# Attention stage of a two-layer block: features on partitions, weight chunks as the stationary operand, 512 tokens moving, scores one batch at a time

## What was changed

The stage is rewritten. Its activations stay with features on partitions. 80 chunks of 128 weight columns (12 of the three projections and 8 of Wo, for each of four groups of 512 tokens) are read from DRAM in a layout that the host prepares, through three buffers; ScalarE casts the high part and GpSimd subtracts the low part in place. A chunk is the stationary operand, and 512 tokens move. The scores are taken for one batch in four matmuls of 256 columns; the softmax of a batch is 128 x 1024, and sums and normalises the probabilities ahead of their transposes. The product with the values gives the head outputs with features on partitions. The residual is read from a transposed copy of x that the host prepares. The code is unrolled over the 32 batches ("turns"), with a list that says which chunk stands in which turn.

```diff
+def attention_order():
+    start = [("mix", 0, f) for f in range(KC)]
+    for j in range(12):
+        start.append(("qkv", 0, j))
+        if 4 <= j:
+            start.append(("mix", 1, j - 4))
+        if j in (5, 7):
+            start.append(("v", 0, (j - 5) // 2))
+    turns = []
+    for gr in range(NTB):
+        first, second = [[] for _ in range(KC)], [[] for _ in range(KC)]
+        chunks = [("qkv", gr + 1, j) for j in range(12)] if gr + 1 < NTB else []
+        out = [("wo", gr - 1, j) for j in range(KC)] if gr else []
+        if gr == 0:
+            first[0] = chunks[0:2]
+            counts = (2, 2, 2, 1, 1, 1, 1)
+            at = 2
+        elif gr + 1 < NTB:
+            mix = [("mix", gr + 1, f) for f in range(KC)]
+            first[0] = mix[0:1]
+            second[0] = mix[1:2]
+            for j in range(3):
+                second[0] += [out[j], mix[j + 2]]
+            for j in range(3, 6):
+                first[1] += [out[j], mix[j + 2]]
+            first[1] += out[6:]
+            second[1] = chunks[0:1]
+            counts = (0, 2, 2, 2, 2, 2, 1)
+            at = 1
+        else:
+            second[0] = out[0:1]
+            for u in range(1, KC):
+                first[u] = out[u:u + 1]
+            counts, at = (), 0
+        for u, n in enumerate(counts):
+            first[u + 1] += chunks[at:at + min(n, 1)]
+            second[u + 1] += chunks[at + 1:at + n]
+            at += n
...
+        NW, NR, GU, C = 3, 3, KC, KC
...
+        wr = sb("wr", [P, NW, C, P])
+        wl = nc.alloc_sbuf_tensor_at("attn_wl", [P, NW, C, P], F32R, offset=nc.sbuf_base - 4 * NW * C * P)
+        acts = [[sb(f"act{s}{part}", [P, C, TB], F32R) for part in "hl"] for s in range(2)]
...
+        q = sb("q", [P, 2, 2, GU, GRP, SEQ])
+        kT = sb("kT", [P, 2, 2, TB])
+        kblk = sb("kblk", [P, 3, 2, GRP, SEQ])
+        vT = sb("vT", [P, 2, TB + SEQ])
+        vblk = sb("vblk", [P, 2, GU, 4, 2 * HD])
+        prob = sb("prob", [P, 2, 4 * GRP, SEQ])
+        probT = sb("probT", [P, 2, 2, TB])
+        top = sb("top", [P, 2, 4 * GRP])
...
+        pj_ps = ps("pj_ps", [P, 3, TB])
         s_ps = ps("s_ps", [P, 2, TB])
-        pv_ps = ps("pv_ps", [P, GRP, HD + 1])
-        tr_ps = ps("tr_ps", [P, 2, TB])
...
+            def load_w(n):
+                kind, gr, j = WEIGHT[n]
+                sp.dma_start(wr[:, n % NW, :, :], g["attn_w"][j + (12 if kind == "wo" else 0)]).then_inc(w_in[n % NW], 16)
...
+            def low_w(n):
+                pool.wait_ge(w_hi, n + 1)
+                nc.gpsimd.tensor_tensor(wl[:, n % NW, :, :], wr[:, n % NW, :, :], wh[:, n % NW, :, :].bitcast(F32), ALU.subtract).then_inc(w_lo, 1)
...
+            def high_w(n):
+                act.wait_ge(w_in[n % NW], 16 * (n // NW + 1))
+                if n >= NW:
+                    act.wait_ge(pj_full, BANK[WEIGHT[n - NW]] + 1)
+                nc.scalar.copy(wh[:, n % NW, :, :], wr[:, n % NW, :, :]).then_inc(w_hi, 1)
...
+            def exponent(u):
+                act.wait_ge(sub_done, u + 1)
+                nc.scalar.activation(prob[:, u % 2, :, :], prob[:, u % 2, :, :], ACT.Exp, scale=HD ** -0.5).then_inc(exp_done, 1)
+            def turned(u):
+                act.wait_ge(t_full, TURNED["t", u] + 1)
+                if u >= 2:
+                    act.wait_ge(pv_full, u - 1)
+                nc.scalar.copy(probT[:, u % 2, :, :], t_ps[:, :, :]).then_inc(t_out, 1)
+            def context_high(u):
+                act.wait_ge(pv_full, u + 1)
+                b = u % GU
+                nc.scalar.copy(context(u // GU)[0][:, :, b * SEQ:(b + 1) * SEQ], pv_ps[:, :].rearrange("p (c n) -> p c n", n=SEQ)).then_inc(ctx_hi, 1)
...
+            def rope(w):
+                _, gr, j = w
+                n = BANK[w]
+                dst = cols(kT[:, gr % 2, j, :]) if j < 2 else q[:, gr % 2, (j - 4) // 4, :, (j - 4) % 4, :]
+                r = rot[:, roped(gr, j) % 2, :]
+                dve.wait_ge(pj_full, n + 1)
+                if roped(gr, j) > 2:
+                    dve.wait_ge(rope_done, roped(gr, j) - 2)
+                nc.vector.stream_shuffle(r, pj_ps[:, n % 3, :], [(d + HD // 2) % HD for d in range(HD)]).then_inc(chain, 1)
+                link.n += 1
+                tt(dst, cols(pj_ps[:, n % 3, :]), table("cos"), ALU.mult).then_inc(pj_out, 1)
+                dve.wait_ge(chain, link.n)
+                link(tt(cols(r), cols(r), table("sin"), ALU.mult))
+                tt(dst, dst, cols(r), ALU.add).then_inc(rope_done, 1)
...
+            def softmax(u):
+                pr = prob[:, u % 2, :, :]
+                dve.wait_ge(s_full, 2 * u + 2)
+                if u >= 2:
+                    dve.wait_ge(t_full, TURNED["t", u - 2] + 1)
+                tt(pr, s_ps[:, :, :].rearrange("p a (n k) -> p (a n) k", k=SEQ), cst(g, "causal")[:, None, :].to_broadcast([P, 4 * GRP, SEQ]),
+                   ALU.add).then_inc(s_read, 1)
+                dve.wait_ge(s_read, u + 1)
+                link(nc.vector.tensor_reduce(top[:, u % 2, :], pr, AX, ALU.max))
+                tt(pr, pr, top[:, u % 2, :, None].to_broadcast([P, 4 * GRP, SEQ]), ALU.subtract).then_inc(sub_done, 1)
+                dve.wait_ge(exp_done, u + 1)
+                link(nc.vector.tensor_reduce(den[:, u % 2, :], pr, AX, ALU.add))
+                link(nc.vector.reciprocal(den[:, u % 2, :], den[:, u % 2, :]))
+                tt(pr, pr, den[:, u % 2, :, None].to_broadcast([P, 4 * GRP, SEQ]), ALU.mult).then_inc(p_done, 1)
+            def context_low(u):
+                high, low = context(u // GU)
+                b = u % GU
+                dve.wait_ge(ctx_hi, u + 1)
+                tt(low[:, :, b * SEQ:(b + 1) * SEQ], pv_ps[:, :].rearrange("p (c n) -> p c n", n=SEQ),
+                   high[:, :, b * SEQ:(b + 1) * SEQ].bitcast(F32), ALU.subtract).then_inc(ctx_lo, 1)
...
+            def product(w):
+                kind, gr, j = w
+                n, s = BANK[w], WAT[w] % NW
+                bank_free(n)
+                if kind == "qkv":
+                    high, low = tokens(gr)
+                    pe.wait_ge(*emptied(BANK["mix", gr, C - 1]))
+                else:
+                    high, low = context(gr)
+                    pe.wait_ge(ctx_lo, GU * (gr + 1))
+                pe.wait_ge(w_lo, WAT[w] + 1)
+                for k in range(C):
+                    for i, (a, b) in enumerate(((wh[:, s, k, :], high), (wh[:, s, k, :], low), (wl[:, s, k, :], high))):
+                        m = nc.tensor.matmul(pj_ps[:, n % 3, :], a, b[:, k, :], start=k + i == 0, stop=k == C - 1 and i == 2)
+                m.then_inc(pj_full, 1)
...
+            def scores(u):
+                gr, b = u // GU, u % GU
+                if u:
+                    pe.wait_ge(s_read, u)
+                for kc in range(2):
+                    pe.wait_ge(k_blocked, 2 * u + kc + 1)
+                    pe.wait_ge(rope_done, roped(gr, 7 + 4 * kc))
+                    for c in range(2):
+                        m = nc.tensor.matmul(s_ps[:, kc, 256 * c:256 * c + 256], q[:, gr % 2, kc, b, 2 * c:2 * c + 2, :].rearrange("p m t -> p (m t)"),
+                                             kblk[:, u % 3, kc, :, :].rearrange("p i k -> p (i k)"), start=True, stop=True)
+                    m.then_inc(s_full, 1)
+            def turn(u):
+                pe.wait_ge(p_done, u + 1)
+                pe.wait_ge(t_out, TURNED["t", u])
+                flat = prob[:, u % 2, :, :].rearrange("p n k -> p (n k)")
+                for kc in range(2):
+                    for c in range(2):
+                        for r in range(2):
+                            at = 512 * kc + 256 * c + P * r
+                            m = nc.tensor.transpose(t_ps[:, kc, 256 * r + P * c:256 * r + P * c + P], flat[:, at:at + P], ident)
+                m.then_inc(t_full, 1)
+            def weighted(u):
+                gr, b = u // GU, u % GU
+                pe.wait_ge(t_out, TURNED["t", u] + 1)
+                if u:
+                    pe.wait_ge(ctx_lo, u)
+                for kc in range(2):
+                    for r in range(2):
+                        m = nc.tensor.matmul(pv_ps[SEQ * r:SEQ * r + SEQ, 256 * kc:256 * kc + 256], vblk[:, gr % 2, b, 2 * kc + r, :],
+                                             probT[:, u % 2, kc, 256 * r:256 * r + 256], start=True, stop=True)
+                m.then_inc(pv_full, 1)
...
+            for u, (a, b) in enumerate(turns):
+                if u:
+                    turn(u - 1)
+                scores(u)
+                work(a)
+                if u:
+                    weighted(u - 1)
+                work(b)
+            turn(BATCH - 1)
+            weighted(BATCH - 1)
+            work(end)
...
+def attention_layout(inputs):
+    x, wq, wk, wv, wo = (np.asarray(inputs[n]) for n in ("x", "L0_attn_Wq", "L0_attn_Wk", "L0_attn_Wv", "L0_attn_Wo"))
+    kv = [m.reshape(D, 2, P) for m in (wk, wv)]
```

(263 more changed lines are left out.)

343 lines of the change are left out of this document (86 added, 257 removed), and 2 rows, old and new, of the table NAMES.

## The program it belongs to

```python
# x: (32, 64, 1024); 32 heads of 32 features, 8 key/value heads, float32
x = x + attn(einsum('bct,bcd->bdt', x, weights[subjects]), Wq, Wk, Wv, Wo)
# attn: q, k, v projections; rotary on q and k; softmax(q k^T / sqrt(32), causal, inside a batch) v; @ Wo
x = x + L0_ffn(L0_cond2(x))        # mixture of experts, then a clustered dense layer
x = x + L1_attn(L1_cond(x))        # SwiGLU, then a masked dense layer
x = x + L1_ffn(L1_cond2(x))        # a long convolution, then a dense layer with experts
```

## Baseline

| | before |
|---|---|
| median of three runs | 3658.39 us |
| the profiled execution, own time | 3657.76 us |
| its span in the profile | 3656.2 us |
| PE busy in the span | 3504.5 us (96%) |
| DVE / ACT / POOL busy | 1873.1 / 865.3 / 610.2 us |
| last matmul record of the attention stage starts | 889.41 us |
| first matmul of the next stage starts | 900.92 us |

### One profiled run, no edit

The page is one execution under the profiler, slowest core; times in us unless marked ns, Lnnn a source line. Parts: engine busy times, 40 slices in busy tenths (PEclk is TensorE's granted clock), DMA queues, the critical chain, the costliest instruction groups (busy, mean ns, idle before and its releaser), DMA issues. The chain is left out here.

```text
span 3656.2 us, 48453 instructions
## 1 busy us (share of the span) xinstructions
PE 3504.5 (96%) x18249; PEld 2940.8 (80%) x18249; DVE 1873.1 (51%) x2838; ACT 865.3 (24%) x1242; POOL 610.2 (17%) x468
## 2 busy tenths in 40 slices
PE   6999999998899979999999999999999968999999
PEld 5777777775788868888888788888888756889999
DVE  5656665663333245555555655555555576342222
ACT  3333333333210031212212332122212222330000
POOL 1111111110240031111111241111111334000000
PEclk9999999998999989999999989999999879999999
DMA  3110010102661152222222442222222232343332
GB/s 133 34 35 30 23 35 29 35 24 99 239 189 67 67 150 74 70 66 75 71 70 65 121 151 65 70 66 72 70 70 76 63 151 88 95 150 99 110 116 70
DMA packets 250529, 309.15 MB, mean 85 GB/s; under 512 B 70212, under 2 KB 186052, under 8 KB 247876
## 3 DMA queue, kind: packets, MB, share of 16 engines
q1 hardware_dynamic: 246308, 284.22, 25.3%
q0 software_dynamic: 4128, 23.60, 2.1%
HBM read 273.91 MB, written 57.44 MB: 91 GB/s over the span
## 5 line engine op out<-in xcount | busy, mean ns | idle before, releaser
L1400 DVE TENSOR_TENSOR swiglu_y_acc<-swiglu_y_acc,swiglu_d_ps 128x512 f32<-128x512 f32 x704 | 478.7, 686 | 570.7 <-PE swiglu_d_ps L1507 547.3
L1505 PE MATMUL swiglu_gu_ps<-swiglu_xh,swiglu_wts 128*128 128x512 f32 (+1 forms) x1504 | 572.7, 383 | 23.9 <-DVE swiglu_xl L1382 23.5
L1507 PE MATMUL swiglu_gu_ps<-swiglu_xh,swiglu_wts 128*128 128x512 f32 (+1 forms) x1504 | 566.6, 379 | 0.0
L1506 PE MATMUL swiglu_gu_ps<-swiglu_xl,swiglu_wts 128*128 128x512 f32 (+1 forms) x1504 | 566.4, 379 | 0.0
L1172 POOL TENSOR_TENSOR swiglu_wts<-swiglu_raws,swiglu_wts 32x1024 fp32r<-32x1024 f32 x88 | 218.0, 2477 | 1079.5 <-ACT swiglu_wts L1246 1079.5
L1505 PEld LDWEIGHTS swiglu_gu_ps<-swiglu_xh,swiglu_wts 128*128 128x128 f32 (+1 forms) x1504 | 279.8, 186 | 76.8 <-POOL swiglu_wts L1178 13.6
L1507 PEld LDWEIGHTS swiglu_gu_ps<-swiglu_xh,swiglu_wts 128*128 128x128 f32 (+1 forms) x1504 | 280.0, 186 | 57.5
L1506 PEld LDWEIGHTS swiglu_gu_ps<-swiglu_xl,swiglu_wts 128*128 128x128 f32 (+1 forms) x1504 | 280.4, 186 | 50.7 <-issue 0.2
L1505 PE MATMUL swiglu_d_ps<-swiglu_ph,swiglu_wts 128*128 128x512 f32 x672 | 270.4, 402 | 7.1 <-DVE swiglu_y_acc L1400 7.1
L1507 PE MATMUL swiglu_d_ps<-swiglu_ph,swiglu_wts 128*128 128x512 f32 x672 | 263.3, 392 | 0.0
L1506 PE MATMUL swiglu_d_ps<-swiglu_pl,swiglu_wts 128*128 128x512 f32 x672 | 262.3, 390 | 0.0
(11 more groups left out here) (374 smaller groups left out, 6735.9 us busy)
## 6 DMA issues: line engine op xcount, KB each, us to landing
swiglu_raws<-in_WguT SPq DMA_DIRECT2D x86, 512.0 KB, 3.6
swiglu_raws<-own_lora_b SPq DMA_DIRECT2D x264, 128.0 KB, 3.6
conv_toep<-krev SPq DMA_DIRECT2D x32, 1024.0 KB, 5.5
swiglu_raws<-in_WdT SPq DMA_DIRECT2D x44, 512.0 KB, 3.6
moe_x<-own_x SPq DMA_DIRECT2D x8, 2048.0 KB, 12.3
own_lora_b<-in_lora POOLq DMA_DIRECT2D x32, 352.0 KB, 3.1
attn_probT<-in_x SPq DMA_DIRECT2D x16, 512.0 KB, 3.2
attn_prob<-in_x SPq DMA_DIRECT2D x16, 512.0 KB, 3.3
```

The costliest lines, as they stand in the source:

```text
L1400: tt(y, y, d_ps[:, bank, :], ALU.add).then_inc(added, 1)
L1505: mm(out, wh, rh, start=start, stop=False)
L1506: mm(out, wh, rl, start=False, stop=False)
L1507: return mm(out, wl, rh, start=False, stop=stop)
```

## On the chip

New time over old: 0.9551, so faster.

The kernel after the change takes 3494.92 us in the median, against 3658.86 us before: the ratio is 0.9551, 95% interval 0.9532 to 0.957, so it is faster by 4.5%, about 164 us.

A forecast was written before the change was run, and what follows sets the result against it. Attention was taken as TensorE-bound: 227 us less work plus 15 at the start, minus 40 for stretched turns, 10 for the clock and a few for the tail, about 185 us less, so 3473 us, range 3435 to 3525.

The forecast's parts named there:

- That TensorE bounds the stage: Attention stage: TensorE bounds it throughout, busy 547.93 of 556.00 us in its loop, at a granted clock of 0.99.
- How much work goes: TensorE in attention: scores, values and transposes shrink by 7.1 us a batch, 227 us for 32; projections keep their cost.
- The kinds that the forecast named: Scores, probability transposes (saving 1.1 us a batch), values, and transposes of queries, keys, head outputs and result (about 1.8).
- Scores were to save 1.8 us a batch: Scores per batch: from half of eight matmuls at about 0.9 us (3.6) to four of 256 columns (about 1.8).
- The matmuls with the values: Per batch: 16 matmuls at about 0.26 us (4.2) become four of 256 columns (about 1.8).
- The chunks themselves: Projections: 1920 matmuls of 512 columns stay, three starting 0.70 us apart from the next three; 448 us either way.
- The start: Start of the attention stage: gains about 15 us, as the first product no longer waits for resident weights.
- The turns with one chunk: Thirteen or so turns need 10.3 us of PE, softmax chain about 13: stretched about 3 each, 40 us; lower clock may take 10.
- a hint or a lump: Softmax turns: GpSimd's new subtractions may slow DVE (926 ns per 512); a lower clock in stretched turns may take 10 us.
- The way to a slower kernel: Every turn a DVE and GpSimd chain over 25 us, weight buffers late behind in-place subtraction: 3720 us in all; chance 0.03.

## Looking back

### Why the prediction was right, and which of its terms were off

The change rewrites the attention stage: features on partitions, weight chunks as the stationary operand, scores inside one batch. The kernel went from 3658.9 to 3494.9 us, 164 us less; forecast were 185 us less, 3473 us, with a range of 3435 to 3525. The main cause is less work for TensorE inside the attention, in a stage that TensorE bounds: added up by distances between starts, its work there fell from 854 to 632 us, and 58 us of that came back as idle time.

- **That TensorE bounds the stage.** It was busy for 98% of the old loop, and that reading held. In the old kernel, with half of the scores' columns, half of the probability transposes and half of the matmuls with the values left out from the second tile on, 120 us of TensorE's work went and the kernel took 95.6 us less. In the new one, with these three kinds issued twice, 105 us were added and it took 80.4 us more. So these kinds of work cost most of their price in either arrangement; they make up 174 of the 222 us, with the result's transposes in the sum (scores 50, values 78, transposes of probabilities and result 46). Most of the rest is transposes of queries, keys and head outputs that the new layout does not need, 40 us; no run puts these back alone.
- **How much work goes: 7.1 us a batch, 227 us, with the weight chunks unchanged.** The kinds that the forecast named lost 214 us, 13 less than forecast; the chunks lost 9, and the token mixing took 1 more, so that it is 222. That the total comes so near is in part luck. The parts: the scores' records start only 0.46 us ahead of the next matmul before the change, but the three matmuls behind them take 1.09 us instead of 0.70, so that a scores matmul costs 0.85 us, near the 0.9 that was reckoned. Scores were to save 1.8 us a batch and saved 1.6. The matmuls with the values were put at 4.2 us a batch before and 1.8 after, and took 3.5 and 1.1.
- **The chunks themselves, taken as unchanged.** They cost 9 us less: a matmul of 512 columns starts every 0.227 us where it did every 0.233.
- **The start, taken as 15 us gained, because the first product no longer waits for resident weights.** Those waits (9.6 and 2.1 us for the low parts) went, but the first token-mixing matmul, which waits for a DMA, starts at 14.5 us where it started at 7.1. In the first 50 us TensorE stood idle for 26 us in the old kernel, and in the new one's start, up to the first turn, for 22 us: 4 us gained. The first product begins at 28.1 us, later than the old one's at 20.5.
- **The turns with one chunk, taken as stretched to 13 us, 40 us in all, and 10 us for the clock.** There are fourteen waits for the softmax, 44.5 us of idle, and a turn with one chunk takes 13.86 us where the wait is 2.86. Two of the fourteen, 6.1 and 6.3 us, stand behind the last turns of groups 1 and 2; why they are longer is open. Two things that the sum had as a hint or a lump make up a good part of it. GpSimd's subtraction of a chunk's low part falls on the softmax's last pass, and the multiply takes 2.86 us instead of 1.22; and behind ten of the eleven waits of 2.86 to 2.92 us the clock is down: transposes and scores run at a granted clock of 0.59 in the turn shown and take 4.2 us instead of 2.7. With the subtraction made to wait for the softmax, the multiply takes 1.23 us, the clock stays at 1.00, such a turn of the last group takes 10.55 us and the kernel 3465.5 us, 29.5 us less; 15 us of that are idle time and 11 us work of TensorE, and as stretches at the lower clock are left in that run too, the clock costs more than the 10 us of the forecast.
- **What the sum did not have, and the main part of its error.** In the first turn of a group, DVE subtracts the low part of the last batch's context behind the whole new softmax, and the first output chunk waits for it: 6.0, 5.6 and 9.5 us. With that order turned round the kernel took 3480.1 us, 14.9 us less. The forecast priced turns by their number of chunks and looked at no group's first turn. These 21 us are as large as the whole error of the forecast (21 us), and that is a coincidence of size: the start fell short by another 11 us and the waits for the softmax were 4.5 us over, while the chunks, and 9 us of waits in the old loop that also went, made up for them. The whole account is 222 us of work, 4 in the start and 9 of the old loop's waits, against 44.5 and 21 us of new waits and 5 of smaller ones: 164 us. So the mechanism held, and the sum came near by terms that missed both ways.
- **The way to a slower kernel**, weight chunks that arrive late behind the subtraction in place, did not come about: one wait of 2.9 us in the start is all that TensorE spent on it.

The Trainium skill, "SBUF — State Buffer", in its section "SBUF: two separate sides", says that DVE and GpSimd share a port pair, that an operation of DVE with two SBUF inputs contends for it with a GpSimd operation that reads SBUF, and that whoever starts first holds it while the other one waits. The trace agrees: the subtraction runs from 600.26 to 602.60 us, the multiply starts at 600.82 and ends at 603.68, 1.08 us after it, and DVE's passes with an operand in PSUM keep their time beside GpSimd (0.69 us at 595.69 us in the kernel with the wait).

Left open are the 5.3 us that the later stages lost in the profiled pair. They took 2755.3 us before the change and also in the old kernel with matmuls left out, 2760.7 after it, and 2756.7 to 2757.4 in the three other traces of the new stage; so 1.4 to 2.1 us come with the new stage, and the rest stands in that one trace alone.

### What to carry to other kernels

- In a stage that TensorE fills, price the change by the distance between the starts of its rows, kind by kind, and add a slow matmul behind a plain fp32 one to that one. Then look for what ends the gaps: each chain that a batch must go through, and each place where the order of the work changes, a group's first and last turn above all.
- An engine with time to spare is not free help: put its passes where the engine that is on the chain works from PSUM or reduces (a reduction of DVE over 128x1024 kept its 1.22 us with GpSimd at work beside it throughout, at 317.63 us), not beside its passes with two SBUF operands. Here one wait more, in an engine that was busy for 256 of 724.5 us, was worth 29.5 us.
- A wait of TensorE ahead of a burst can be paid twice, by itself and by the burst's clock. Here that was so behind ten of eleven waits of 2.86 to 2.92 us, and behind none of about 1.2 us. When a chain is shortened, look whether the clock comes back too: it doubled what was cut here.

### What the runs showed of the hardware

- The matmuls with the values have 64 stationary columns and write one half of the PSUM partitions after the other; eight such records of 256 columns take 1.02 us. The scores' eight records of 256 columns, with 128 stationary columns, take 1.54 us and slow the next matmul by 0.2 us. The Trainium skill, "TensorEngine Tiling (Array Packing)", section "Key Properties", says that different tiles of the array can load and multiply in parallel. That these halves do so is a reading that fits the two numbers; no run here isolates it.
- A plain fp32 matmul of 512 columns shows two records that start 0.43 us apart (500.57 and 501.00 us before the change), and the next matmul starts 0.46 us after the first of them; but the three matmuls behind it take 0.39 us longer. The distance to the next start shows little more than half of its price.
- GpSimd needs 2.34 us for a subtraction of 128x1024; DVE's subtraction of the same size takes 1.23 us (232.29 us).
- Where the multiply had started first (236.18 us, GpSimd at 237.08 us), it took its 1.22 us, and GpSimd's subtraction took 2.55 us instead of 2.34.
